# Rows of beta for groups 1 to 7: written to HBM and loaded as broadcast rows instead of transposed on TensorE

## The diff under test

The left terms are written to a scratch tensor in HBM in token order, in four parts of 1,024 tokens, as `lR` becomes ready. For each of groups 1 to 7 one DMA reads 512 of them as a row and spreads it over the 128 partitions (`left_row`, 256 KB). ScalarE takes the exponential from there, with its read rearranged from token order to the order of the transposed columns, and does so at piece 6 of the group before in place of piece 3 (for group 1 behind the ninth mask of group 0 in place of the sixth). The transposes of groups 1 to 7 go; group 0 keeps them. Both kinds of DMA stand in SyncE's own order among the loads of the adjacency, with waits of their own. The waits that guarded the bank BETA move to `fold`.

```diff
+        left_rows = nc.dram_tensor("left_rows", (N,), FP32, kind="Internal").ap()
+        left_row = sb("left_row", [P, GI])
...
+            def lefts_out(k):
+
+                if k:
+                    sp.wait_ge(lefts, k)
+                else:
+                    sp.wait_ge(beta_in, 1)
+                sp.dma_start(left_rows.rearrange("(g p i) -> p g i", p=P, i=IT)[:, 2 * k:2 * k + 2],
+                             lR[:, XT * k:XT * (k + 1)].rearrange("p (g i) -> p g i", i=IT)).then_inc(left_out, 16)
+
+            def left_row_in(g):
+
+                sp.wait_ge(left_out, 16 * (g // 2 + 1))
+                if g >= 2:
+                    sp.wait_ge(beta_ok, g)
+                sp.dma_start(left_row[:], left_rows[g * GI:(g + 1) * GI].rearrange("(a j) -> a j", a=1).broadcast_to([P, GI])).then_inc(left_in, 16)
+
             for n in range(RING, G * C):
+                if n == RING + 3:
+                    lefts_out(0)
+                if n == RING + 5:
+                    left_row_in(1)
+                if n % (2 * C) == 2 * C - 1 and n < 6 * C:
+                    lefts_out((n + 1) // (2 * C))
+                if n % C == 1 and n > C + 1:
+                    left_row_in(n // C)
...
             def beta_exp(g):
 
-                act.wait_ge(brow_ps, g + 1)
+                if g == 0:
+                    act.wait_ge(brow_ps, 1)
+                    row = ps[:, BETA]
+                else:
+                    act.wait_ge(left_in, 16 * g)
+                    row = left_row[:].rearrange("p (q i) -> p i q", i=IT)
                 if g >= 2:
                     act.wait_ge(masked, (g - 1) * NB)
-                nc.scalar.activation(beta_row[:, g % 2], ps[:, BETA], ACT.Exp, scale=SLOPE - 1.0).then_inc(beta_ok, 1)
+                nc.scalar.activation(beta_row[:, g % 2], row, ACT.Exp, scale=SLOPE - 1.0).then_inc(beta_ok, 1)
...
                 for n in (5, 6):
                     test(n)
-                beta_exp(1)
                 normal_x(3)
                 for n in range(7, C + TEST_AHEAD):
+                    if n == C + TEST_AHEAD - 1:
+                        beta_exp(1)
                     test(n)
...
-                    if c == 3 and g < G - 1:
+                    if c == 6 and g < G - 1:
                         beta_exp(g + 1)
...
             def beta_rows(g):
 
-                if g == 0:
-                    pe.wait_ge(beta_in, 1)
-                if g >= 1:
-                    pe.wait_ge(beta_ok, g)
-                if g >= 2:
-                    pe.wait_ge(lefts, g // 2)
-                if g == 3:
-                    pe.wait_ge(ln_cols_ok, 1)
-                if 0 < g - W1_GROUP - 1 <= E // 2:
-                    pe.wait_ge(bias_ready, g - W1_GROUP - 1)
+                pe.wait_ge(beta_in, 1)
                 for i in range(IT):
                     last = nc.tensor.transpose(ps[:, BETA, i * P:(i + 1) * P],
                                                lR[:, g * IT + i:g * IT + i + 1].broadcast_to([P, P]), ident[:])
...
                 if e == 0:
                     pe.wait_ge(ld_w1, 16)
+                    pe.wait_ge(ln_cols_ok, 1)
+                elif e % 2 == 0:
+                    pe.wait_ge(bias_ready, e // 2)
...
-                        pe.wait_ge(beta_ok, g + 1)
+                        pe.wait_ge(beta_ok, 1)
...
-                    if b == 10 and g < G - 1:
-                        beta_rows(g + 1)
                     if b in (21, 22) and 0 <= g - W1_GROUP < E // 2:
-                        if b == 21 and g < G - 1:
-                            pe.wait_ge(beta_ok, g + 2)
                         fold(2 * (g - W1_GROUP) + b - 21)
```

More of the change, by code:

```diff
@@ L217, in build @@
             sem(n) for n in ("rowmax", "row_maxima_everywhere", "allmax", "v_ready", "beta_in", "beta_row_ok"))
-        brow_ps = sem("brow_ps")
+        brow_ps, left_out, left_in = sem("brow_ps"), sem("left_rows_out"), sem("left_row_in")
         var_ready, rstd_ready = sem("var_ready"), sem("rstd_ready")
```

## What the kernel has to compute

```python
in_fts = context @ W_common.T
left = in_fts @ w_left + b_left
right = in_fts @ w_right + b_right
logits = left[:, None] + right[None, :]
logits = jnp.where(logits >= 0, logits, 0.2 * logits)
logits = jnp.where(adj_tensor <= 0.0, -jnp.inf, logits)
coefs = jax.nn.softmax(logits, axis=-1)
x = coefs @ relation            # relation = layernorm(x), 4096 x 128
return jax.nn.relu(x)
```

## The kernel as it stood

| what | value |
|---|---|
| time before, median of 3 runs | 483.33 us (482.34 to 484.71) |
| profiled execution, its own time | 482.65 us |
| its span | 480.5 us |
| TensorE busy | 430.6 us, 90% |
| VectorE busy | 335.9 us, 70% |
| ScalarE busy | 304.6 us, 63% |
| GpSimd busy | 238.6 us, 50% |
| DMA, mean over the span | 212 GB/s |

### One profiled run, no edit

One profiled execution on the slowest core, in us unless ns is written; L12 is line 12 of the kernel. 1 busy time (PEld: TensorE's weight loads), 2 busy tenths in 40 slices (PEclk: granted clock), 3 DMA queues, 4 the chain that ended last, 5 costly groups with the idle time before them and its releaser, 6 DMA issues.

```text
span 480.5 us, 11698 instructions
## 1 busy us (share of the span) xinstructions
PE 430.6 (90%) x3764; PEld 425.1 (88%) x3765; DVE 335.9 (70%) x1050; ACT 304.6 (63%) x597; POOL 238.6 (50%) x433
## 2 busy tenths in 40 slices
PE   2689999999999999999999999789799999999900
PEld 2589999999999999999999999789789999999800
DVE  1999888898877787788778788665675545454316
ACT  1269885666757757747847845276867777777600
POOL 3137114155255255356256257366678776766620
PEclk9779999999999999999999999999999999999965
DMA  7999999997995898895895812022253323222159
GB/s 246 399 386 324 326 358 299 334 368 276 321 299 184 284 351 288 281 300 172 260 325 174 261 68 56 18 68 54 62 162 107 93 74 85 73 81 74 40 183 363
DMA packets 60566, 101.84 MB, mean 212 GB/s; under 512 B 5216, under 2 KB 19200, under 8 KB 60512
## 3 DMA queue, kind: packets, MB, share of 16 engines
q1 hardware_dynamic: 54944, 91.08, 58.2%
q0 software_dynamic: 4848, 9.94, 6.3%
q10 hardware_dynamic: 720, 0.13, 0.2%
HBM read 87.67 MB, written 13.47 MB: 210 GB/s over the span
## 4 chain that ended last, share of the span: by engine, by line
PE 76%; DVE 6%; DMA 5%; SPq 4%; issue 3%; ACT 3%; POOL 1%; DVEq 1%; ACTq 0%; POOLq 0%
PE psum L1160 45%; PE psum L1259 11%; PE psum L1248 8%; PE psum L1144 6%; DMA wide<-in_L_gnn_context 2%; DMA adj_ring<-results 2%; PE psum L1175 1%; PE psum L1195 1%; PE psum L1236 1%; DVE products L763 1%; ACT hidden_T L682 1%; DVE p_buf L986 1%; SPq L328 1%; SPq L329 1%; DMA tile_rows<-routed_rows 1%
## 5 line engine op out<-in xcount | busy, mean ns | idle before, releaser
L1160 PE MATMUL psum<-x_norm_aug,p_buf 128*128 128x129 f32 x2048 | 247.2, 277 | 0.6 <-DVE p_buf L986 0.6
L1160 PEld LDWEIGHTS psum<-x_norm_aug,p_buf 128*128 128x128 f32 x2048 | 237.5, 193 | 1.1 <-DVE p_buf L986 0.8
L986 DVE SCALAR_TENSOR_TENSOR p_buf<-beta_row,right_weight,psum 128x512 f32<-128x512 f32 x256 | 186.4, 743 | 31.7 <-PE psum L1160 25.4
L535 ACT ACTIVATE mask_ring<-adj_ring 128x1024 uint8<-128x1024 f32 x126 | 124.2, 1044 | 3.7 <-DMA adj_ring<-in_adj 3.7
L519 POOL DMA_INDIRECT results<-y_out,tile_dest x78 | 77.2, 989 | 21.1 <-issue 17.8
L1259 PE MATMUL psum<-wide,hidden_T 128*128 x624 | 76.5, 276 | 5.5 <-ACT hidden_T L682 5.3
L1259 PEld LDWEIGHTS psum<-wide,hidden_T 128*128 128x128 f32 x624 | 72.8, 192 | 6.6 <-issue 6.6
L436 POOL DMA_INDIRECT routed_rows<-payload,slot x64 | 63.4, 991 | 19.0 <-issue 18.5
L682 ACT ACTIVATE hidden_T<-psum,ln_and_b_columns 128x256 f32<-128x256 f32 x156 | 61.3, 478 | 14.3 <-PE psum L1248 13.5
L1248 PE MATMUL psum<-tile_T_high,w_of_tile 128*128 128x256 f32 x312 | 64.8, 290 | 0.0
L425 POOL TENSOR_TENSOR held_pool<-held_pool 128x1 f32<-128x1 f32 x47 | 12.9, 275 | 78.6 <-DVE slot L864 61.4
(11 more groups left out here) (188 smaller groups left out, 420.4 us busy)
## 6 DMA issues: line engine op xcount, KB each, us to landing
adj_ring<-in_adj SPq DMA_DIRECT2D x64, 1024.0 KB, 7.8
tile_rows<-routed_rows SPq DMA_DIRECT2D x39, 130.0 KB, 2.2
wide<-in_L_gnn_context SPq DMA_DIRECT2D x8, 512.0 KB, 9.2
adj_ring<-results SPq DMA_DIRECT2D x8, 512.0 KB, 7.1
x_rows<-in_x SPq DMA_DIRECT2D x4, 512.0 KB, 12.5
wide<-in_L_ffn_W SPq DMA_DIRECT2D x1, 2048.0 KB, 16.0
out<-adj_ring SPq DMA_DIRECT2D x4, 512.0 KB, 4.6
results<-y_out,tile_dest POOLq DMA_INDIRECT x78
```

The costliest lines, as they stand in the source:

```text
L535: last = nc.scalar.activation(mring[:, n % RING, at], ring[:, n % RING, at], ACT.Sign)
L986: nc.vector.scalar_tensor_tensor(pbuf[:, b % DEEP], beta_row[:, g % 2], wv[:, b:b + 1], turned_mask(b), ALU.max, ALU.mult).then_inc(masked, 1)
L1160: last = nc.tensor.matmul(at, pbuf[:, b % DEEP, i * P:(i + 1) * P], xh[:, b], start=(b == 0 and i % 2 == 0), stop=(b == NB - 1), skip_grou ...
```

## Timing with the edit

Change in run time: -0.51%.

| what | before | after |
|---|---|---|
| median of 17 runs each | 483.89 us | 481.61 us |
| lowest and highest | 482.34 to 485.26 | 479.05 to 483.41 |
| profiled execution, its own time | 482.65 us | 483.14 us |
| its span | 480.5 us | 481.1 us |

The ratio is 0.9949, 95% interval 0.9936 to 0.9961: 2.5 us faster (1.9 to 3.1). The execution that was profiled after the change is one of the longer ones, 1.5 us over its median, so its trace shows what goes wrong beside what goes right, and its span can't be set against the one before as if it were the result.

What follows compares the result with a forecast made beforehand. TensorE alone was taken to bound the kernel from 58 to 306 us. 483.3 us less 3.1 us for 28 transposes, with nothing added for transfers, gave 480.2 us; predicted 480.3 us, range 478.9 to 484.0.

Steps and rivals of the forecast that it cites:

- TensorE alone sets the pace from 58 to 306 us: Groups 1 to 7: TensorE busy 247.40 of 248.00 us at clock 1.00, so a pass taken from it shortens the stretch.
- 0.11 us for a pass, 3.1 us for all, 4.2 us at most: Groups 0 to 6: 28 transposes removed at 0.11 us each gain 3.1 us; their busy time, 4.2 us, is the upper bound.
- The exponential stays on ScalarE, which has slack: Groups 1 to 7: ScalarE has 159.46 us of work in 248.00 us and keeps the exponential; no cost counted.
- The transfers are small, and the buffers between load and mask cover them: Early part: loads held some 6 us should be covered by four pieces in the ring and four in the masks.
- Seven loads are 7 us of transfers in a stage with a DMA share of 0.79: Seven loads of 256 KB, 1.8 MB, take about 7 us at 257 GB/s, spread over 250 us at DMA share 0.79.
- SyncE waits some 6 us for the second part of the left terms: End of group 0: SyncE waits for these values before issuing the next adjacency pieces, holding the loads some 6 us.
- The strongest way to the other side: Group 1's masks or beta row come late, TensorE stands still 6 us once, 3.1 us still gained: about 486.2 us.

## Afterwards

### Why the prediction was right, and the term it left out

The kernel takes 2.5 us less than before (ratio 0.9949, 0.9936 to 0.9961) because TensorE no longer does 28 transposes in a stage in which it sets the pace. The main cause is shown from three sides. With the transposes taken away and nothing put in their place (the removal alone) the kernel took 479.97 us (ratio 0.9931, 3.3 us less than before), and the graph stage was 3.1 us shorter in the trace. With the whole change made and the transposes put back as well it took 484.23 us, 0.4 us more than before (0 to 1.0), and the graph stage, from the largest right term to the last group's sums, had its old length of 286.6 us. With 84 more transposes in the old kernel it took 8.3 us more (7.2 to 9.3).

**TensorE alone sets the pace from 58 to 306 us, so a pass taken out shortens the stretch: right.** It was busy for 247.40 of 248.00 us before the change, and taking 28 passes out, with nothing in their place, shortened the stage by 3.1 us, 0.11 us a pass, none of it lost.

**0.11 us for a pass, 3.1 us for all, 4.2 us at most: right.** The price was read from the chain of waits, where four passes hold 0.44 us, and not from the 272 ns of one record or the 4.2 us of busy time. The removal alone gave 3.1 us of stage; 84 passes more gave 8.9 us of stage, 0.106 us each.

**The exponential stays on ScalarE, which has slack: right for TensorE, but it was not free there.** It takes 1.12 us in place of 0.57 us, mainly because it reads the loaded row with a step of 16 bytes between values. With the same exponential reading the row in order it took 0.615 us, so the order of the read is the cause. The Trainium skill, "SBUF — State Buffer", section "Specifications (TRN2)", says that SBUF is read in lines of 16 bytes and that a read which goes to a new line each time pays for it; here each fp32 value lies in another line, and the trace agrees: 1.125 us against 0.615 us. With the transposes gone and no transfers in the kernel, this longer and later exponential left the graph stage at 283.4 us, no longer than with a short one at the old place, 283.5 us.

**The transfers are small, and the buffers between load and mask cover them: right in the main, with one term left out of the sum.** The sum was 3.1 us of gain and nothing for the additions; the measured gain is 2.5 us (1.9 to 3.1). The missing term is what the transfers cost. With the stores and loads left out and the late exponential kept, the gain was 3.7 us (2.8 to 4.7). Three comparisons size the term: 0.4 us (0 to 1.0) by the kernel that has both the additions and the transposes, 0.9 us by the ratios of the change and of the removal alone, 1.3 us by those of the change and of the kernel without transfers. The runs don't fix it closer.

How the term arises is seen in the traced execution, at two boundaries at which TensorE waited, 2.1 us in all: a piece of the adjacency, or a scatter of token rows, comes late, ScalarE stands still before a mask or a payload, and the copy of the last group's sums, which TensorE needs, stands behind it in ScalarE's order. That these waits are the lost part of the median as well is not shown. The trace with both additions and transposes has none of them, and with the copy taken ahead of the mask they fell to 0.6 us while the ratio stayed at 0.9947. The other place where that execution lost time is the stage of the experts, 1.0 us, with a lower clock at its start that kernels without the transfers show too. The slack at the end of group 0 was small before the change already, since the copy there began at 62.39 us, right as the group ended. I counted the buffers between the loads and the masks, and did not look at what else waits in ScalarE's queue behind a mask.

**Seven loads are 7 us of transfers in a stage with a DMA share of 0.79: this prices them as if bytes were all, and more of them are dear.** With each broadcast load done four times the kernel took 500.42 us, 18.8 us over the change, 0.9 us for each load more. Two things make it more than the bytes say. Four such loads in a row moved 148 GB/s where the pieces of the adjacency go at about 400, and at two of TensorE's three longest stops its granted clock fell to the lower level, so that it was slow after the stop as well. The mean share of the stage was not the one to price them by: TensorE's longest wait, 4.9 us, came at 62 us, after a stretch with a share of 1.03.

**SyncE waits some 6 us for the second part of the left terms: wrong in its place.** These left terms were ready at 58.0 us, and SyncE, held by the masks until then as before, came to their store at 61.31 us and waited for nothing. What did hold it were the landings of the stores: 6.2 us in three parts, each a broadcast load that stood in SyncE's order until the store ahead of it had landed. A store of 4 KB took 6.7 to 11.6 us from issue to landing. Most of that is waiting behind a piece: the first went out at 30.58 us, just after a piece of 1 MB, its 256 packets of 16 bytes ran from 39.2 to 41.4 us, and the piece landed at 41.8 us. The Trainium skill, "DMA: Bandwidth & Descriptors", section "Bandwidth", gives each small descriptor a fixed cost beside its bytes. The packet records of the trace agree, 9 ns for 16 bytes against 88 ns for 2 KB, but for 256 packets on 16 engines that is an estimated 0.14 us and can't be the hold. The first part of the hold, 1.7 us, delayed no piece: the next one went out 5.24 us after the last, against 5.09 us before.

**The strongest way to the other side, late masks and one standstill of TensorE for 6 us, 486.2 us: the time did not come, the mechanism in part.** In the traced execution TensorE stood still at the end of group 0, but for 0.9 us, and a second time for 1.1 us, ending at 203 us, where I had not looked.

What stays open: where the lost part of the median lies, and whether the copy of the sums ahead of the mask would win it. That order took the waits from 2.1 to 0.6 us in the trace and left the ratio at 0.9947 (0.9928 to 0.9966), the same as without it. Nor was it tried to make the loads cheaper, say with one load of left terms for two groups.

### What to carry to other kernels

Price a pass of TensorE by what it holds in the chain of waits, not by its record or its busy time, and count it as time only in a stage where that engine has no idle time. When work moves from TensorE to transfers, price the transfers where they fall and not by the mean of the stage, by the rate that such a pattern reaches, and follow a late piece through everything that stands behind it in the order of the engine that waits for it. Take a suspected cost four times over before you call it small: the first seven loads and their stores cost some 0.4 to 1.3 us together, and the next 21 loads cost 0.9 us each.

### What the runs showed of the hardware

The transfers of the changed kernel from 40 to 44 us, where the first store of 16-byte elements ends (share in tenths and GB/s in slices of 0.1 us):

```profile
DMA  9976987999999926399096004072396999989998
GB/s 291 271 246 205 246 266 266 287 226 289 266 184 124 165 82 102 82 102 82 20 82 61 20 0 41 20 102 82 123 307 266 328 348 410 369 328 389 492 389 348
DMA packets 503, 0.83 MB, mean 208 GB/s; under 512 B 98, under 2 KB 98, under 8 KB 503
```

The fall to a mean of 73 GB/s from 41.2 to 42.8 us is not the time of the small packets. Between 39 and 40 us 190 packets under 512 bytes passed while the transfers moved 320 GB/s, and from 42.0 to 42.8 us none passed, at 51 GB/s. What the packet records show in the fall is long packets of 2 KB: 343 and 291 ns on average in its two halves, the longest 1.6 us, against 88 ns otherwise. It goes with the store: from 40 to 42 us the four traces with it moved 180 to 199 GB/s, the four without it 232 to 319. Why the 2 KB packets take so long beside it is open.

Broadcasts of one 2 KB row of HBM to 128 partitions, four in a row, moved 148 GB/s with the DMA engines mostly busy, where loads with a separate 2 KB run for each descriptor reached about 400. Their 2 KB packets took 238 ns on average. The seven single broadcasts of the changed kernel landed after 2 us each that moved 278 to 376 GB/s, pieces of the adjacency included. So the low rate is shown for several in a row alone.

TensorE's granted clock takes either level at the same place of the kernel. From 309 to 315 us, at the change of stage, before (first) and after the change:

```profile
core 0: us, PE busy (x) PEld busy (x) DVE busy (x) ACT busy (x) POOL busy (x), PEclk, DMA share, GB/s
309.00:312.00 3.00, 1.03 (x8) 0.86 (x9) 1.93 (x5) 1.73 (x6) 2.38 (x3) 1.00 0.16 54
312.00:315.00 3.00, 2.87 (x25) 2.64 (x23) 2.80 (x19) 1.87 (x4) 0.97 (x1) 1.00 0.13 40
```

```profile
309.00:312.00 3.00, 1.27 (x7) 1.09 (x6) 2.13 (x6) 1.91 (x6) 2.39 (x3) 0.73 0.14 46
312.00:315.00 3.00, 3.00 (x21) 3.00 (x20) 2.79 (x18) 0.86 (x2) 0.48 (x2) 0.71 0.07 22
```

The idle time is about the same, and the clock fell in one and not in the other. The stage of the experts took 171.2 to 171.9 us in the five traces without this fall at its start and 172.9 to 173.6 us in the three with it (the change, the change with transposes, the change without transfers). The last of these has no transfers, so the fall isn't theirs. All three have the exponential at its late place, but so have two of the five without the fall; what decides it is open. A fall elsewhere need not cost this: in the trace with the transposes four times over the clock was 0.57 from 349 to 353 us, and its stage took 171.6 us. In the trace of the change the stage is 1.0 us longer, and with a start 0.4 us later that is more than its gain of 0.8 us in the stage before, which is why its span shows none of the gain.
